# One more wait in GpSimd's queue: p2_lo after VectorE's alpha of the same pair

## The chip, the cores and the metric

The kernel runs on one core of a Trainium2 chip. The metric is the device time of one execution in microseconds (us). The core has five engines that run their own queues in order and meet only at semaphores: TensorE (PE, with its weight loads as PEld), VectorE (DVE), ScalarE (ACT), GpSimd (POOL) and SyncE (SP, which issues all the DMAs here).

## The reference

The input is a batch of 128 graphs of 128 nodes with 256 features, `x`, and their adjacency matrices `adj`. Two layers follow each other, each with a layer norm and a residual:

```python
h = jnp.maximum(_layernorm(x), 0.0)
x = x + L0(h, adj)      # w = softmax over nodes of sum(q k^T / 8 * adj); returns w * v
h = jnp.maximum(_layernorm(x), 0.0)
x = x + L1(h, adj)

# L1:
Xw = X @ Wv + bv
sj = Xw @ aw[:d, 0];  si = Xw @ aw[d:, 0]
e = leaky_relu(sj[:, None, :] + si[:, :, None] + ab[0], 0.2)
alpha = A * exp(e)
transition = alpha / (sum(alpha, -1, keepdims=True) + 1e-12)
H = 0; Xk = X
for k in range(3):
    H = H + Xk @ Wk[k] + bk[k]
    Xk = transition @ Xk
return relu(H)
```

## The kernel before

The batch is worked in 64 pairs of graphs (`G = 2`), a pair in each step of a software pipeline. All five engines walk the same steps (`over_steps`: some steps written out at both ends, between them a loop of four steps a turn), and in step s an engine works on several pairs at once: the first layer of pair s + 1 and s, the second layer's norm of pair s - 2, its attention of pair s - 3 and its propagation and output of pair s - 4. The order on each engine is that of the code; a step function tells for each engine what it does, and semaphores are waited for with the number of the step (`st.done(-3)`: as often as the pair s - 3 needs it).

Products that must have float32 accuracy are made from float32r halves: a tensor is rounded into a `_hi` part, and a `_lo` part holds what is left. ScalarE mostly writes the `_hi`, and VectorE or GpSimd subtracts for the `_lo`.

What the second layer does with a pair, in order:

- TensorE transposes the normed rows xn1 into T1 and makes p2 = h1 @ [Wk[2], attention columns] in CC (lines 585 and 590). ScalarE copies it to `p2s` (L380) and rounds it into `p2_hi` (L381).
- GpSimd adds the constants to p2's attention column, `b1` and `b2` (L297, L300); then it works out the norm's scale and shift of two other pairs (`rstd` L309, `mr` L313, `nmr` L318); then `p2_lo` = p2s - p2_hi (L324), a subtraction of 512 elements a partition, both operands in SBUF. With `vareps` (L289) at the head of the step that is all that GpSimd does in a step.
- TensorE transposes the other attention column into A (L720), ScalarE makes the exponentials `e1` and `e2` from it (L387, L388), and VectorE takes their maximum, `emax` (L537: two SBUF operands, 256 elements a partition), and multiplies it by the adjacency into `alpha`, with row sums (L544: two SBUF operands, two instructions each with a read of the accumulator).
- VectorE adds 1e-12 to the sums (`rsum1`, L549: two elements a partition) and takes the reciprocal (`rinv`, L552). Behind them in its queue stand a maximum over PSUM for the first layer (`wmax` L556), `h0_lo` of the next pair (L560: one operand in PSUM, one in SBUF) and the update of the output rows `x1s` of the pair before (L567: both operands in SBUF).
- ScalarE scales alpha by rinv into `tnat` (L353), in the next step's code. TensorE waits for h0_lo, then for tnat, and transposes tnat (L661); after that it works on the first layer and then multiplies the transposed matrix with p2_hi and p2_lo (L595).

In GpSimd's queue before, p2_lo waits only for p2_hi (and, by order, for nmr). In the profile p2_lo and p2_hi are called p_lo and p_hi, rsum1 rsum, h0_lo h_lo. alpha's semaphore is also waited for by SP, before it loads the adjacency of a later pair (L254).

Of the kernel before, what the change touches and what calls it, by code (L numbers as in the profile page):

```python
# [83 lines left out]
def over_steps(eng, pairs, step):  # L84

    last = pairs + 4
    lo, hi = 2 * RING, (pairs - 3) // RING * RING
    for s in range(FIRST, lo):
        step(Step(s // RING * RING, s % RING, pairs, True))
    with eng.Fori(lo // RING, hi // RING) as turn:  # L90
        for j in range(RING):
            step(Step(turn * RING, j, pairs, False))
    for s in range(hi, last):
        step(Step(s // RING * RING, s % RING, pairs, True))


def build(nc, x, adj2, wqk_t, wv_t, w1v_t, w1_bv, w1_aw, w1_ab, w1_wk, w1_bk, out):
# [16 lines left out]
    with ExitStack() as ctx:  # L114
# [6 lines left out]
        def sem(name):  # L121
            return ctx.enter_context(nc.semaphore(name))
# [90 lines left out]
        emax_ready, alpha_ready, rsum1_ready, rinv_ready, t_ready = (  # L213
            sem("emax_ready"), sem("alpha_ready"), sem("rsum1_ready"), sem("rinv_ready"), sem("t_ready"))
# [49 lines left out]
        @block.gpsimd  # L264
        def _(pool):

            pool.memset(ident[:, :], 0.0).then_inc(consts, 1)
            pool.wait_ge(consts, 1)
            pool.affine_select(out=ident[:, :], in_=ident[:, :], compare_op=ALU.not_equal, fill=1.0, base=0,
                               pattern=[[-1, P]], channel_multiplier=1).then_inc(consts, 1)  # L270
            pool.memset(eps_c[:, :], EPS).then_inc(consts, 1)
            pool.memset(mhalf[:, :], -0.5).then_inc(consts, 1)
            pool.memset(zero_c[:, :], 0.0).then_inc(consts, 1)
            pool.memset(slope_c[:, :], SLOPE).then_inc(consts, 1)
            pool.wait_ge(consts, 6)

            def step(st):
                if st.at(1):

                    pool.wait_ge(w_hi, 2)  # L280
                    pool.tensor_tensor(out=w01_lo[:, :, :], in0=w01_f[:, :, :], in1=w01_hi[:, :, :].bitcast(F32),
                                       op=ALU.subtract).then_inc(w_lo, 1)
                    pool.wait_ge(w_hi, 3)
                    pool.tensor_tensor(out=w2_lo[:, :, :], in0=w2_f[:, :, :], in1=w2_hi[:, :, :].bitcast(F32),
                                       op=ALU.subtract).then_inc(w_lo, 1)
                if st.has(2) or st.has(-2):

                    pool.wait_ge(mv_ready, st.stepped())
                    pool.tensor_tensor(out=vareps[:, :, :].rearrange("p l g -> p (l g)"),  # L289
                                       in0=mv[:, :, :, 1].rearrange("p l g -> p (l g)"),  # L290
                                       in1=eps_c[:, :], op=ALU.add).then_inc(vareps_ready, 1)
                if st.has(-3):

                    if st.at(3):
                        pool.wait_ge(e_const_ready, 3)
                    pool.wait_ge(p2_saved, st.done(-3))
                    pool.tensor_tensor(out=b1[:, :], in0=p2s[:, :, SI], in1=e_const[:, :].broadcast_to([P, G]),  # L297
                                       op=ALU.add).then_inc(b1_ready, 1)
                    pool.wait_ge(b1_ready, st.done(-3))
                    pool.tensor_tensor(out=b2[:, :], in0=b1[:, :], in1=slope_c[:, :],  # L300
                                       op=ALU.mult).then_inc(bias_ready, 1)
                if st.has(2) or st.has(-2):

                    if st.has(1):
                        pool.wait_ge(xn0_ready, st.done(1))
                    if st.has(-3):
                        pool.wait_ge(xn1_ready, st.done(-3))
                    pool.wait_ge(vareps_ready, st.stepped())
                    pool.tensor_tensor(out=rstd[:, :, :].rearrange("p l g -> p (l g)"),  # L309
                                       in0=vareps[:, :, :].rearrange("p l g -> p (l g)"),  # L310
                                       in1=mhalf[:, :], op=ALU.pow).then_inc(rstd_ready, 1)
                    pool.wait_ge(rstd_ready, st.stepped())
                    pool.tensor_tensor(out=mr[:, :, :].rearrange("p l g -> p (l g)"),  # L313
                                       in0=mv[:, :, :, 0].rearrange("p l g -> p (l g)"),
                                       in1=rstd[:, :, :].rearrange("p l g -> p (l g)"),
                                       op=ALU.mult).then_inc(mr_ready, 1)
                    pool.wait_ge(mr_ready, st.stepped())
                    pool.tensor_tensor(out=nmr[:, :, :].rearrange("p l g -> p (l g)"), in0=zero_c[:, :],  # L318
                                       in1=mr[:, :, :].rearrange("p l g -> p (l g)"),
                                       op=ALU.subtract).then_inc(norm_ready, 1)  # L320
                if st.has(-3):

                    pool.wait_ge(p2_hi_ready, st.done(-3))
                    pool.tensor_tensor(out=p2_lo[:, :, :], in0=p2s[:, :, 0:D], in1=p2_hi[:, :, :].bitcast(F32),  # L324
                                       op=ALU.subtract).then_inc(p2_lo_ready, 1)

            over_steps(pool, PAIRS, step)

        @block.scalar
# [441 lines left out]
```

## Time and profile before

| what | us |
|---|---|
| median of 3 runs | 682.06 |
| lowest and highest run | 679.57, 684.75 |
| span of the profiled execution | 678.2 |
| TensorE busy | 651.0 (96%) |
| VectorE busy | 597.1 (88%) |
| ScalarE busy | 502.2 (74%) |
| GpSimd busy | 210.9 (31%) |

The span runs from the first to the last instruction of the profiled execution; the time of a run holds what lies around it too. The granted clock of TensorE is 0.99 of its full 2.4 GHz over the span. Busy times of TensorE are modelled at their ends, since matmuls are pipelined, so that distances between starts say more than durations. "POOL" is GpSimd, "PEld" the loading of weights; a line such as L537 is one of the kernel.

### The profile page before, as it was taken

To read this page: it belongs to the slowest core of one execution; us is meant where nothing else is said; L and a number is where in the kernel's file an instruction comes from. 1 tells how busy PE (TensorE), PEld (TensorE's weight loads), DVE (VectorE), ACT (ScalarE), POOL (GpSimd) and SP (SyncE) were. 2 spreads that over 40 slices of the span, in tenths; PEclk is the share of its full clock that TensorE was granted. 3 is DMA by queue.
4 is the path that set the end of the run, shared out by engine and by line. 5 is a ranking of instruction groups with operands and counts; after the bars stand their busy time and mean duration, and the time that the engine had idled before them with its cause. 6 is when DMAs were issued, how large, how long until landed. Compare 5 with 4: busy or idle time off the path is not lost.

```text
span 678.2 us, 14673 instructions
## 1 busy us (share of the span) xinstructions
PE 651.0 (96%) x4272; PEld 587.6 (87%) x4272; DVE 597.1 (88%) x2190; ACT 502.2 (74%) x1220; POOL 210.9 (31%) x476
## 2 busy tenths in 40 slices
PE   8799999999999999999999999999999999999886
PEld 7689989989988988988998998898898899899765
DVE  3789998999999999999999999999999999998873
ACT  4578777777777777877877777777777787787662
POOL 3343233223223323313323322322332332332340
PEclk8999999999999999999999999999999999999997
DMA  5222222221222222222222222123222222221101
GB/s 178 63 63 79 77 88 71 78 93 62 77 93 65 74 93 77 66 89 77 76 78 89 65 77 93 62 77 93 66 74 93 77 70 85 80 76 63 48 28 36
DMA packets 54441, 52.02 MB, mean 77 GB/s; under 512 B 3731, under 2 KB 54422, under 8 KB 54422
## 3 DMA queue, kind: packets, MB, share of 16 engines
q1 hardware_dynamic: 54422, 51.79, 24.2%
q8 instruction: 9, 0.15, 0.1%
q14 instruction: 10, 0.08, 0.0%
HBM read 35.00 MB, written 16.78 MB: 76 GB/s over the span
## 4 chain that ended last, share of the span: by engine, by line
PE 52%; DVE 29%; ACT 11%; issue 4%; DMA 1%; SPq 1%; POOL 1%; DVEq 0%; ACTq 0%; POOLq 0%
PE DD L595 14%; DVE emax L537 13%; PE CC L585 9%; PE A L585 7%; ACT e L387 7%; PE A L590 6%; DVE h_lo L560 5%; DVE alpha L544 5%; PE CC L590 5%; PE T L661 4%; PE A L701 4%; ACT e L388 3%; PE A L720 2%; DVE rsum L549 2%; DVE wmax L556 2%
## 5 line engine op out<-in xcount | busy, mean ns | idle before, releaser
L289 POOL TENSOR_TENSOR vareps<-mv,eps_c 128x4 f32<-128x4 f32 x68 | 13.5, 199 | 416.5 <-DVE mv L500 416.5
L585 PE MATMUL DD<-w_hi,h_hi 128*128 128x512 f32 x256 | 106.8, 417 | 0.0
L537 DVE TENSOR_TENSOR emax<-e 128x256 f32<-128x256 f32 x64 | 87.0, 1360 | 16.1 <-ACT e L388 16.1
L585 PE MATMUL DD<-w_lo,h_hi 128*128 128x512 f32 x256 | 100.9, 394 | 0.0
L353 ACT ACTIVATE tnat<-alpha,rinv 128x128 f32<-128x128 f32 x128 | 44.5, 394 | 68.3 <-DVE rinv L552 68.3
L585 PE MATMUL A<-w_hi,h_hi 128*128 128x384 f32 x256 | 92.2, 360 | 0.0
L585 PE MATMUL A<-w_lo,h_hi 128*128 128x384 f32 x256 | 86.7, 339 | 0.0
L370 ACT ACTIVATE qkvs<-A 128x768 f32<-128x768 f32 x64 | 52.0, 812 | 45.4 <-PE A L590 45.4
L590 PE MATMUL DD<-w_hi,h_lo 128*128 128x512 f32 x256 | 80.7, 396 | 0.0
L600 PE MATMUL T<-ident,xn 128*128 128x128 f32 x512 | 77.4, 274 | 1.1 <-ACT xn L397 1.1
L324 POOL TENSOR_TENSOR p_lo<-p2s,p_hi 128x512 fp32r<-128x512 f32 x64 | 76.6, 1196 | 0.0
L397 ACT ACTIVATE xn<-x1s,nmr,rstd 128x256 f32<-128x256 f32 x128 | 71.2, 622 | 3.5 <-POOL nmr L318 3.5
L600 PEld LDWEIGHTS T<-ident,xn 128*128 128x128 f32 x512 | 61.9, 142 | 11.4 <-issue 2.7
L590 PE MATMUL A<-w_hi,h_lo 128*128 128x384 f32 x256 | 71.1, 359 | 0.5 <-DVE h_lo L560 0.5
L335 ACT ACTIVATE xn<-xs,nmr,rstd 128x256 f32<-128x256 f32 x128 | 69.3, 591 | 0.2 <-POOL nmr L318 0.2
L309 POOL TENSOR_TENSOR rstd<-vareps,mhalf 128x4 f32<-128x4 f32 x68 | 68.9, 1014 | 0.7
L585 PE MATMUL CC<-w_hi,h_hi 128*128 128x258 f32 x256 | 67.5, 286 | 0.1
L585 PE MATMUL CC<-w_lo,h_hi 128*128 128x258 f32 x256 | 67.2, 283 | 0.0
L387 ACT ACTIVATE e<-A,b 128x128 f32<-128x128 f32 x128 | 47.1, 368 | 25.4 <-PE A L720 24.8
L519 DVE TENSOR_TENSOR hb<-DD,bk_sum 128x256 f32<-128x256 f32 x128 | 53.8, 421 | 9.8 <-PE DD L595 4.1
L590 PEld LDWEIGHTS DD<-w_hi,h_lo 128*128 128x128 f32 x256 | 48.0, 188 | 11.6
L585 PEld LDWEIGHTS DD<-w_hi,h_hi 128*128 128x128 f32 x256 | 48.2, 188 | 9.8 <-DVE hb L519 0.8
(98 smaller groups left out, 1847.8 us busy)
## 6 DMA issues: line engine op xcount, KB each, us to landing
xs<-x_dram SPq DMA_DIRECT2D x64, 256.0 KB, 2.7
adjs<-adj_dram SPq DMA_DIRECT2D x64, 256.0 KB, 2.7
out_dram<-x1s SPq DMA_DIRECT2D x64, 256.0 KB, 2.2
w_f<-w_wk_dram SPq DMA_DIRECT2D x3, 256.0 KB, 4.1
w_f<-wv_t_dram SPq DMA_DIRECT2D x1, 256.0 KB, 3.9
wvt_f<-w1v_t_dram SPq DMA_DIRECT2D x1, 256.0 KB
w_f<-wqk_t_dram SPq DMA_DIRECT2D x1, 128.0 KB, 2.7
aw_f<-w_aw_dram SPq DMA_DIRECT2D x1, 2.0 KB
```

The source lines that it names most:

```text
L309: pool.tensor_tensor(out=rstd[:, :, :].rearrange("p l g -> p (l g)"), in0=vareps[:, :, :].rearrange("p l g -> p (l g)"), in1=mhalf[:, :], ...
L324: pool.tensor_tensor(out=p2_lo[:, :, :], in0=p2s[:, :, 0:D], in1=p2_hi[:, :, :].bitcast(F32), op=ALU.subtract).then_inc(p2_lo_ready, 1)
L335: last = act.activation(xn0[:, g], xs[:, st.slot(1), g], ACT.Identity, bias=nmr[:, 0, g:g + 1], scale=rstd[:, 0, g:g + 1])
L370: act.activation(qkvs[:, st.j % 2], A[:, :, 0:QKV], ACT.Copy).then_inc(qkv_saved, 1)
L387: act.activation(e1[:, g], A[:, g, 0:N], ACT.Exp, bias=b1[:, g:g + 1])
L397: last = act.activation(xn1[:, g], x1s[:, st.slot(-2), g], ACT.Identity, bias=nmr[:, 1, g:g + 1], scale=rstd[:, 1, g:g + 1])
L519: dve.tensor_tensor(out=hb[:, g], in0=DD[:, g, 0:D], in1=bk_sum[:, :], op=ALU.add).then_inc(hb_ready[g], 1)
L537: dve.tensor_tensor(out=emax[:, :, :], in0=e1[:, :, :], in1=e2[:, :, :], op=ALU.max).then_inc(emax_ready, 1)
L585: nc.tensor.matmul(out_, h_hi[:, c, g], w[:, c], start=(c == 0 and n == 0), stop=False)
L590: last = nc.tensor.matmul(out_, h_lo[:, c, g], w_hi_[:, c], start=False, stop=stop and c == C - 1)
L595: return nc.tensor.matmul(out_, t[:, g], v[:, g], start=False, stop=stop, **group)
L600: last = nc.tensor.transpose(out_[:, c, g], src[:, g, c * P:(c + 1) * P], ident[:, :])
```

## The change

One wait is put in front of p2_lo in GpSimd's queue, in every step that has one (64 in all): besides p2_hi of the pair, alpha of the same pair must be complete. No instruction that computes is added, taken away or changed.

```diff
                 if st.has(-3):
 
                     pool.wait_ge(p2_hi_ready, st.done(-3))
+                    pool.wait_ge(alpha_ready, st.done(-3))
                     pool.tensor_tensor(out=p2_lo[:, :, :], in0=p2s[:, :, 0:D], in1=p2_hi[:, :, :].bitcast(F32),
                                        op=ALU.subtract).then_inc(p2_lo_ready, 1)
```

## Rows read from the trace of the kernel before

**Rows 1.** Page, part 1: busy us (share of span) and count.

```profile
PE 651.0 (96%) x4272; PEld 587.6 (87%) x4272; DVE 597.1 (88%) x2190; ACT 502.2 (74%) x1220; POOL 210.9 (31%) x476
```

**Rows 2.** Chain of waits, one loop step: start us, us, what.

```profile
340.01 0.61 DVE h_lo L560
...
340.70 0.41 PE T L661 x2
```

**Rows 3.** Table of waits: who <- whom: us in total, times, longest us.

```profile
POOL vareps L289 <- DVE mv L500: 416.5, 68, 6.5
...
PEld T L661 <- DVE h_lo L560: 26.5, 59, 0.5
```

**Rows 4.** Timeline, TensorE, three stretches: start us, us, engine, line, instruction.

```profile
39.30 0.34 PE L585 MATMUL A<-w_lo,h_hi 128*128 128x384 f32 x1
39.48 0.38 PE L661 MATMUL T<-ident,tnat 128*128 128x128 f32 x2
...
49.00 0.34 PE L585 MATMUL A<-w_lo,h_hi 128*128 128x384 f32 x1
49.48 0.41 PE L661 MATMUL T<-ident,tnat 128*128 128x128 f32 x2
...
330.15 0.34 PE L585 MATMUL A<-w_lo,h_hi 128*128 128x384 f32 x1
330.67 0.41 PE L661 MATMUL T<-ident,tnat 128*128 128x128 f32 x2 [0.18 <-DVE h_lo L560]
```

**Rows 5.** Timeline of one loop step: GpSimd, VectorE and ScalarE around emax.

```profile
337.30 1.19 POOL L324 TENSOR_TENSOR p_lo<-p2s,p_hi 128x512 fp32r<-128x512 f32 x1
337.34 1.44 DVE L537 TENSOR_TENSOR emax<-e 128x256 f32<-128x256 f32 x1 [0.20 <-ACT e L388]
...
337.65 1.12 ACT L397 ACTIVATE xn<-x1s,nmr,rstd 128x256 f32<-128x256 f32 x2
...
339.35 0.08 DVE L544 DVE_READ_ACCUMULATOR alpha<-emax,adjs 128x1 f32 x1
339.46 0.17 DVE L549 TENSOR_SCALAR rsum<-rsum 128x2 f32<-128x2 f32 x1
...
339.67 0.17 DVE L552 RECIPROCAL rinv<-rsum 128x2 f32<-128x2 f32 x1
...
339.94 0.67 DVE L560 SCALAR_TENSOR_TENSOR h_lo<-T,h_hi 128x512 fp32r<-128x512 f32 x1
...
340.53 0.67 DVE L567 SCALAR_TENSOR_TENSOR x1s<-hb,x1s 128x512 f32<-128x512 f32 x1
```

**Rows 6.** Instructions of line 537: duration ns min/median/max, first and last start.

```profile
L537 DVE TENSOR_TENSOR emax<-e x64: 425/1437/1471, 36.1 to 667.2; 128x256 f32<-128x256 f32 x64
```

**Rows 7.** Timeline of the last steps: VectorE, then GpSimd, then ScalarE.

```profile
647.72 0.42 DVE L537 TENSOR_TENSOR emax<-e 128x256 f32<-128x256 f32 x1 [0.19 <-ACT e L388]
...
648.83 1.03 DVE L549 TENSOR_SCALAR rsum<-rsum 128x2 f32<-128x2 f32 x1
...
657.34 1.22 DVE L544 SCALAR_TENSOR_TENSOR alpha<-emax,adjs 128x128 f32<-128x128 f32 x1
...
647.74 0.46 POOL L313 TENSOR_TENSOR mr<-mv,rstd 128x4 f32<-128x4 f32 x1
...
648.59 1.25 POOL L324 TENSOR_TENSOR p_lo<-p2s,p_hi 128x512 fp32r<-128x512 f32 x1
...
648.67 1.09 ACT L397 ACTIVATE xn<-x1s,nmr,rstd 128x256 f32<-128x256 f32 x2 [0.98 <-POOL nmr L318]
```

**Rows 8.** Timeline, VectorE to GpSimd across one semaphore.

```profile
334.57 0.28 DVE L500 BATCH_NORM_AGGREGATE mv<-stats 128x2 f32<-128x6 f32 x3
...
334.92 0.20 POOL L289 TENSOR_TENSOR vareps<-mv,eps_c 128x4 f32<-128x4 f32 x1 [6.47 <-DVE mv L500]
```

**Rows 9.** Timeline of the first steps: GpSimd, then VectorE.

```profile
16.20 2.37 POOL L281 TENSOR_TENSOR w_lo<-w_f,w_hi 128x1024 fp32r<-128x1024 f32 x1
...
18.18 0.67 DVE L560 SCALAR_TENSOR_TENSOR h_lo<-T,h_hi 128x512 fp32r<-128x512 f32 x1
```

## The prediction

> **What bounds the kernel now.** First the page: TensorE is busy 96% of 678.2 us [rows 1], so a change can win only what TensorE still loses. Then the chain of waits, in the middle of the loop: in each step of about 10.04 us it leaves TensorE after the transposes of p2s, runs over ScalarE's exponentials to VectorE's emax, alpha, rsum, rinv, wmax and h0_lo, and comes back to TensorE at the transposes of tnat [rows 2]. So there is one place in a step where TensorE waits for VectorE; the table of waits counts it: T L661 waits for h_lo L560, 59 times [rows 3].
>
> How long is that wait in TensorE's own time? The matmul ends are modelled, so I read starts [rows 4]. At 39.30 a matmul of A starts and the transpose follows 0.18 us later: no wait. At 49.00 the same pair is 0.48 apart, at 330.15 it is 0.52. In the loop three of four neighbouring steps are like the first of these, one like the second, so the mean is (3 x 0.48 + 0.52) / 4 = 0.49, and TensorE loses 0.49 - 0.18 = 0.31 us a step. The steps agree: from 39.48 to 49.48 are 10.00 us and would be 9.70 had the second transpose come 0.18 after its neighbour at 49.00; the mean of the 28 steps from 49.48 to 330.67 is 10.04. So the step without the wait is 9.70, and a step has 0.34 to give: the wait, and 0.03 that TensorE takes to get going again.
>
> Why is VectorE late? The timeline of the step at 337 [rows 5]: p2_lo (shown as p_lo) starts on GpSimd at 337.30 and ends at 338.49; emax starts at 337.34 and takes 1.44, ending 0.29 after p2_lo. Unobstructed it takes 0.425, the least of its 64 times, while the median is 1.437 [rows 6]. So emax loses 1.01 us in nearly every step to p2_lo, behind which it stands: whichever of the two starts second waits. That works both ways: at 647.72 emax starts 0.02 ahead of GpSimd's mr, keeps its 0.42, and mr takes 0.46 and ends just after it [rows 7].
>
> **The change.** It removes and adds no arithmetic, only one wait in GpSimd's queue, in each of 64 steps. p2_lo now starts after alpha is complete, so nothing of GpSimd's large read lies beside emax or alpha. The wait itself costs GpSimd nothing that counts: behind p2_lo stands only the next step's vareps, and GpSimd idles 416.5 us in all, up to 6.5 at a time, waiting for mv [rows 3]; moving p2_lo's end some 1.3 us later leaves about 5. Its readers are later still: TensorE's product with p2_lo and ScalarE's next p2s come in the following step. No DMA is issued from GpSimd's queue; the adj load on SP waits for alpha and goes about 1 us earlier, which can only help.
>
> What is late next? Call t the moment at which alpha is complete; it is now 339.43 [rows 5] and becomes 338.42, 1.01 earlier. The chain behind it keeps its shape: rsum starts at t + 0.03, rinv at t + 0.24, h0_lo ends at t + 1.18 [rows 5], so at 339.60, and TensorE's transpose may start 0.09 later (340.70 after 340.01 + 0.61), at 339.69 [rows 2]. TensorE itself arrives 0.31 ahead of the old 340.70, at 340.39. So 0.70 us of slack stand where a wait was, and the whole wait goes, not the whole 1.01. The other input, tnat on ScalarE, follows xn, which ends at 338.77 [rows 5], and rinv at t + 0.41 = 338.83; two activations of about 0.35 make it 339.5: hidden too.
>
> The steady gain is therefore 59 x 0.34 = 20.1 us. In the last steps TensorE is not the bound, and three blocks lie there: one more emax (1.01), an rsum of 1.03 in place of 0.17, an alpha of 1.22 in place of 0.29 [rows 5, 7]. Together 2.8 us, so from nothing to 2.8. The rsum's is capped near 0.3, since tnat stands behind xn on ScalarE, which ends at 649.76, and needs rinv, which ended 0.21 behind rsum's 649.86, at 650.07 [rows 5, 7]. Of the others I take two thirds, as the x1s update meets p2_lo there instead: 0.3 + 1.3 = 1.6. Sum: 20.1 + 1.6 = 21.7. The profiled span becomes 678.2 - 21.7 = 656.5; the median of the runs, 682.06, lies 3.9 above the span of before, so the time is 660.4, 3.2% less.
>
> **What p2_lo meets in its new place.** It takes 1.19 and starts when GpSimd sees alpha. GpSimd starts vareps 0.07 after VectorE's mv ends [rows 8], with one wait; with two I allow up to 0.14. It then runs from t + 0.07 or t + 0.14 to about t + 1.3. Four VectorE operations lie in that time. wmax and h0_lo read at most one operand from SBUF; h0_lo at 18.18 ran beside GpSimd's w_lo in its ordinary 0.67 [rows 9], so I cost them at nothing. (Even were h0_lo held until p2_lo gives way, it would end near t + 1.9 = 340.3, still by TensorE's arrival.) The x1s update L567 reads two tensors from SBUF; it starts at t + 1.10 and so may wait 0.1 to 0.2, with nothing of TensorE's near behind it. The dangerous one is rsum, 0.17 alone: at 648.83 it started 0.24 behind a p2_lo and took 1.03 [rows 7]. But it starts at t + 0.03, at least 0.04 ahead of p2_lo, and a lead of 0.02 was enough for emax against mr. I take it as unhindered; its price if not is a rival below.
>
> The Trainium skill bears on this (SBUF — State Buffer, Who interferes with whom): VectorE and GpSimd share one port pair, held by whichever issues first, and not only instructions with two SBUF inputs take it but tensor_scalar too, in its two-port modes. That speaks against this change, since rsum is a tensor_scalar; the trace agrees that rsum is held (1.03) when it comes second. By that page alone, without the order of starts, the sum would be the second rival's; by the rows it is 21.7.
>
> **Rivals.**
> 1. rinv, a reciprocal, is held by p2_lo. No row shows one beside a large GpSimd read. It starts at t + 0.24, behind p2_lo, and would end about 0.03 after it, like rsum [rows 7], at t + 1.29 to 1.36 in place of t + 1.01 + 0.41 = t + 1.42 today. VectorE is then 0.06 to 0.13 a step earlier than now: 3.5 to 8 us, with the last steps about 7: 675. For it: rsum, as small, is held. Against: the row that is held is another operation. Chance 0.08.
> 2. The other side: rsum loses the race, and the block moves from emax to rsum. rsum would end 0.03 behind p2_lo, at t + 1.29 (p2_lo at + 0.07) to t + 1.36; now it ends at t + 1.01 + 0.20 = t + 1.21. That is 0.08 to 0.15 later a step, and TensorE's wait grows by it: 59 x 0.08 to 0.15 = 4.7 to 8.9, so 687 to 691, slower by 0.7 to 1.3%. It decides as soon as p2_lo starts before rsum does, 0.03 after alpha. Against: the 0.07 of vareps, the same in all its steady steps. Chance 0.07.
> 3. The wait goes but TensorE meets another at once, or the edit leaves emax blocked by something else. Then about 682. Against: emax's end follows p2_lo's by 0.29, and the step from 39.48 shows 9.70 possible. Chance 0.05.
>
> **How the numbers follow.** The forecast has 0.80. Its own range: the gain per step may be the bare wait, 0.28 after a little is given back (59 x 0.28 = 16.5, none at the end: 665.5), or 0.36 with all of the end (21.2 + 2.8: 658); with the runs' own spread of about 2.5 us, 656 to 667. With rival 1 the range is 656 to 675. About 1% is what a measurement here can tell from no change: faster by more has the forecast and half of rival 1 and a little of 3, 0.85; slower by more has half of rival 2, 0.04; between them 0.11.
>
> **What would show it.** emax at about 0.43 in all 64 steps and alpha at 0.29; p2_lo starting 0.07 to 0.14 after alpha's last row; rsum still 0.17 and rinv 0.17; T L661 no longer waiting for h_lo L560; the step at 9.7. An rsum or rinv of about 1 us makes the prediction wrong, and which of them says which rival it is; a step of 10.0 with a short emax and short rsum would be rival 3.

## The result, and the profile after

| | before | after |
|---|---|---|
| median of the runs, us | 682.19 (4 runs, 679.57 to 684.75) | 658.00 (4 runs, 657.29 to 659.83) |
| ratio | | 0.9656, 95% interval 0.9628 to 0.9685 |
| span of the profiled execution, us | 678.2 | 656.3 |
| mean step of the loop, us | 10.04 | 9.70 |

The kernel is 3.4% faster by the ratio, which is estimated from the runs and need not be the quotient of the two medians; the forecast was 660.4 us, in a range of 656 to 675.

The page of the kernel after: busy time by engine, and the chain that ended last by engine.

```profile
PE 638.7 (97%) x4272; PEld 590.3 (90%) x4272; DVE 554.9 (85%) x2190; ACT 509.6 (78%) x1220; POOL 214.5 (33%) x476
...
PE 93%; ACT 2%; DVE 1%; POOL 1%; SPq 1%; DMA 1%; issue 1%; POOLq 0%; DVEq 0%; ACTq 0%
```

VectorE's busy time fell by 42 us with the same instructions in it: emax takes 59.8 us less over its 64 times, x1s 10.2 more. What emax lost was waiting, counted as busy. The chain is now TensorE from one end of the loop to the other.

Instructions of single lines after: duration in ns as least/median/most, first and last start in us.

```profile
L538 DVE TENSOR_TENSOR emax<-e x64: 424/426/427, 37.1 to 645.3; 128x256 f32<-128x256 f32 x64
L545 DVE SCALAR_TENSOR_TENSOR alpha<-emax,adjs x128: 286/290/293, 37.7 to 646.1; 128x128 f32<-128x128 f32 x128
L550 DVE TENSOR_SCALAR rsum<-rsum x64: 169/169/170, 38.2 to 646.4; 128x2 f32<-128x2 f32 x64
L553 DVE RECIPROCAL rinv<-rsum x64: 166/166/167, 38.4 to 646.6; 128x2 f32<-128x2 f32 x64
L568 DVE SCALAR_TENSOR_TENSOR x1s<-hb,x1s x64: 691/782/1568, 49.3 to 653.0; 128x512 f32<-128x512 f32 x64
```

emax, whose median was 1437 [rows 6], takes 426 in every step; alpha, rsum and rinv are never held. Only x1s (0.67 before) now waits.

Timeline of one loop step after, VectorE, GpSimd and, last, TensorE at the transposes of tnat.

```profile
338.20 0.42 DVE L538 TENSOR_TENSOR emax<-e 128x256 f32<-128x256 f32 x1 [0.29 <-ACT e L389]
...
339.19 0.08 DVE L545 DVE_READ_ACCUMULATOR alpha<-emax,adjs 128x1 f32 x1
...
339.31 0.17 DVE L550 TENSOR_SCALAR rsum<-rsum 128x2 f32<-128x2 f32 x1
...
339.42 1.20 POOL L325 TENSOR_TENSOR p_lo<-p2s,p_hi 128x512 fp32r<-128x512 f32 x1 [1.30 <-DVE alpha L545]
...
339.51 0.17 DVE L553 RECIPROCAL rinv<-rsum 128x2 f32<-128x2 f32 x1
...
339.78 0.67 DVE L561 SCALAR_TENSOR_TENSOR h_lo<-T,h_hi 128x512 fp32r<-128x512 f32 x1
...
340.38 0.79 DVE L568 SCALAR_TENSOR_TENSOR x1s<-hb,x1s 128x512 f32<-128x512 f32 x1
...
340.99 0.34 PE L586 MATMUL A<-w_lo,h_hi 128*128 128x384 f32 x1
341.16 0.38 PE L662 MATMUL T<-ident,tnat 128*128 128x128 f32 x2
```

This is the step to hold against [rows 5]. p2_lo starts 0.15 behind alpha, rsum 0.04; rsum leads by 0.11. Beside p2_lo run rinv and h0_lo in their usual times, and x1s, which waits 0.12. The transpose follows its neighbour by 0.17, where it was 0.48 or 0.52 [rows 4]. h0_lo ends at 340.45, 0.71 before the transpose.

The table of waits after: who waited for whom, us in total, times, longest us.

```profile
POOL vareps L289 <- DVE mv L501: 318.7, 68, 5.5
POOL p_lo L325 <- DVE alpha L545: 77.6, 64, 2.5
...
PEld DD L596 <- POOL p_lo L325: 2.5, 3, 1.0
...
PEld T L662 <- ACT tnat L354: 1.2, 2, 0.9
```

The 59 waits of T L661 for h_lo [rows 3] are gone. GpSimd's new wait, 77.6 us, comes out of its idle time before vareps. The three waits for p_lo lie in the last steps; there p2_lo ends 0.7 us or more ahead of tt_hi, which the same matmuls wait for, so that they cost nothing.

### The profile page after: what moved, and what is told of

It is laid out like the page before. It is cut to its first block, busy times and chain, and to the rows that moved or that the text cites. A ratio compares the mean times of both kernels' runs of the same rounds, so it can differ in the third digit from the quotient of the medians.

```text
span 656.3 us, 14737 instructions
## 1 busy us (share of the span) xinstructions
PE 638.7 (97%) x4272; PEld 590.3 (90%) x4272; DVE 554.9 (85%) x2190; ACT 509.6 (78%) x1220; POOL 214.5 (33%) x476
## 4 chain that ended last, share of the span: by engine, by line
PE 93%; ACT 2%; DVE 1%; POOL 1%; SPq 1%; DMA 1%; issue 1%; POOLq 0%; DVEq 0%; ACTq 0%
PE DD L586 17%; PE DD L596 14%; PE A L586 14%; PE CC L586 9%; PE DD L591 9%; PE T L601 8%; PE A L591 7%; PE CC L591 5%; PE A L702 4%; PE A L721 2%; PE T L662 2%; PE CC L731 1%; PE T L609 1%; DMA bk_f<-w_bk_dram 1%; POOL rstd L309 1%
## 5 line engine op out<-in xcount | busy, mean ns | idle before, releaser
L325 POOL TENSOR_TENSOR p_lo<-p2s,p_hi 128x512 fp32r<-128x512 f32 x64 | 76.6, 1197 | 77.6 <-DVE alpha L545 77.6
L488 DVE TENSOR_TENSOR u_lo<-DD,u_hi 128x512 fp32r<-128x512 f32 x64 | 44.3, 692 | 17.6 <-ACT u_hi L374 17.6
L586 PEld LDWEIGHTS DD<-w_lo,h_hi 128*128 128x128 f32 x256 | 48.3, 189 | 8.6
```

The source lines that it names most:

```text
L488: dve.tensor_tensor(out=u_lo[:, :, :], in0=DD[:, :, D:2 * D], in1=u_hi[:, :, :].bitcast(F32), op=ALU.subtract).then_inc(u_lo_ready, 1)
L586: nc.tensor.matmul(out_, h_hi[:, c, g], w[:, c], start=(c == 0 and n == 0), stop=False)
```

## The experiments

Each comparison stands against the kernel before on the same chip (678.8 to 679.7 us there). A time with a ratio beside it is the median of four or five runs; one without is a single run, and what it shows rests as much on its steps and rows.

**The read alone, with no wait.** From the kernel before (the rest of p2_lo is set to zero once, at the start):

```diff
-pool.tensor_tensor(out=p2_lo[:, :, :], in0=p2s[:, :, 0:D], in1=p2_hi[:, :, :]...
+pool.tensor_tensor(out=p2_lo[:, :, 0:2], in0=p2s[:, :, 0:2], in1=p2_hi[:, :, 0:2]...
```

> The kernel before, without the new wait, but GpSimd's p2_lo covers only 2 of 256 columns of each graph (the rest of p2_lo is left out, it stays zero), so that its large read is gone and nothing waits for anything new. Theory (emax stands behind p2_lo's read, and TensorE's wait at the transposes of tnat is all that this costs): emax about 0.43 us, steps of 9.70 us, time 656 to 660 us, like the changed kernel. Rival (the new wait helps in another way, by the order or the time at which p2_lo or the adjacency load runs): emax may be short, but the steps stay near 10.0 and the time at 675 to 683 us.

657.61 us, ratio 0.9669 (0.964 to 0.9697), steps of 9.70. Its p2_lo stands where it stood, but small:

```profile
337.89 0.43 DVE L538 TENSOR_TENSOR emax<-e 128x256 f32<-128x256 f32 x1 [0.29 <-ACT e L388]
...
337.76 0.20 POOL L324 TENSOR_TENSOR p_lo<-p2s,p_hi 128x4 fp32r<-128x4 f32 x1
```

The whole gain comes without the wait, once the large read is gone. So the wait brings nothing of its own, and costs nothing that these runs show: it only moves the read.

**The same place, another operand.** From the kernel before, with e2 in free columns of PSUM:

```diff
-last = act.activation(e2[:, g], A[:, g, 0:N], ACT.Exp, ...
+last = act.activation(A[:, g, N:2 * N], A[:, g, 0:N], ACT.Exp, ...
-                      in0=e1[:, :, :], in1=e2[:, :, :],
+                      in0=e1[:, :, :], in1=A[:, :, N:2 * N],
-pe.wait_ge(exps_ready, st.done(-4))
+pe.wait_ge(emax_ready, st.done(-4))
```

> The kernel before, without the new wait, but the second exponential is written to free columns of the PSUM tile A instead of SBUF, so that emax reads one operand from SBUF and one from PSUM (TensorE's next write of A then waits for emax). p2_lo keeps its full read and its old place beside emax. Theory (what stands behind p2_lo is an instruction with two operands in SBUF): emax takes about 0.43 to 0.5 beside p2_lo, alpha's first half (two SBUF operands) now stands behind p2_lo and ends about 0.15 after it, 0.5 to 0.6 earlier in all than before, more than the 0.31 that TensorE waited: steps of 9.70, time 657 to 663 us. Rival (any VectorE instruction beside a large GpSimd read is held, or emax waits for something else): emax stays at 1.4, time 680 to 684 us.

658.56 us (one run), steps of 9.70. The timeline of one step of it:

```profile
338.37 0.42 DVE L537 TENSOR_TENSOR emax<-e,A 128x256 f32<-128x256 f32 x1 [0.26 <-ACT A L388]
338.93 0.69 DVE L544 SCALAR_TENSOR_TENSOR alpha<-emax,adjs 128x128 f32<-128x128 f32 x1
...
338.29 1.20 POOL L324 TENSOR_TENSOR p_lo<-p2s,p_hi 128x512 fp32r<-128x512 f32 x1
```

emax starts 0.08 behind a full p2_lo and is not held (0.42 in all 64 steps), and alpha's first half, the next with two operands in SBUF, is, until 0.13 after p2_lo (in 63 of 64 steps). So a GpSimd read doesn't slow VectorE as such; it holds some of its instructions, and here whether emax is one of them went by where its operand lies.

**A shorter wait.** From the kernel after:

```diff
-pool.wait_ge(alpha_ready, st.done(-3))
+pool.wait_ge(emax_ready, st.done(-3))
```

> The changed kernel, but p2_lo waits for emax of the pair instead of alpha, so that it starts 0.15 us after emax, together with alpha's first half. Theory (whichever starts second waits): emax 0.43, but alpha's second half or its first or rsum is held for about 0.9 us; TensorE has 0.62 of slack there, so about 0.3 us of wait come back in each step: 674 to 682 us. Rival (it is enough to let emax alone): alpha 0.29, time 657 to 661 us.

679.93 us (one run), steps of 10.04: all of the gain is lost. One step:

```profile
338.06 0.29 DVE L545 SCALAR_TENSOR_TENSOR alpha<-emax,adjs 128x128 f32<-128x128 f32 x1
...
338.27 1.28 DVE L545 SCALAR_TENSOR_TENSOR alpha<-emax,adjs 128x128 f32<-128x128 f32 x1
...
338.06 1.35 POOL L325 TENSOR_TENSOR p_lo<-p2s,p_hi 128x512 fp32r<-128x512 f32 x1 [0.56 <-DVE emax L538]
```

emax is short, alpha's first half wins and its second half is held for 0.99 us, in 62 of 64 steps. p2_lo must stand behind the last of the pair of instructions, not behind the first.

**rsum loses its lead.** From the kernel after, one spare instruction ahead of rsum (its two tensors, `spare` and `still`, take 1,048 bytes a partition, and `still` is set once at the start):

```diff
                     last.then_inc(alpha_ready, 1)
+                    dve.bn_stats(out=spare[:, :], in_=still[:, :])
                     dve.wait_ge(alpha_ready, st.done(-3))
                     dve.tensor_scalar(out=rsum1[:, :], in0=rsum[:, :], scalar1=TINY, ...
```

> The changed kernel with one VectorE instruction more in each step, statistics of 256 constant elements into a spare tile (about 0.37 to 0.4 us, one SBUF operand), between alpha and rsum. rsum then starts about 0.4 us behind alpha, after p2_lo (0.145 behind alpha). Theory (rsum needs what p2_lo holds and loses when it starts second): rsum about 1 us, ending 1.37 us behind alpha instead of 0.20; 1.17 late less 0.62 of slack gives a wait of 0.55 in each step: 688 to 696 us, slower than the kernel before. Rival (the order of starts doesn't matter to rsum): 0.4 us stay within the slack, rsum 0.17, time 657 to 661 us.

695.96 us (one run), steps of 10.24, slower than the kernel before. One step:

```profile
335.77 0.42 DVE L552 BATCH_NORM_STATS2 spare<-still 128x6 f32<-128x256 f32 x1
336.11 1.12 DVE L554 TENSOR_SCALAR rsum<-rsum 128x2 f32<-128x2 f32 x1
...
336.00 1.20 POOL L327 TENSOR_TENSOR p_lo<-p2s,p_hi 128x512 fp32r<-128x512 f32 x1 [1.29 <-DVE alpha L548]
```

rsum starts 0.11 behind p2_lo, in place of 0.11 ahead of it, and takes 1.12 in place of 0.17 (1.10 to 1.12 in all 64 steps). That is the second rival, made true.

**The same instruction where it doesn't touch that lead.** The line of the spare instruction moved behind rinv, once, and three times:

> The changed kernel with the same extra VectorE instruction as in the run before (statistics of 256 constant elements, about 0.4 us), but behind rinv and ahead of wmax and h0_lo, so that rsum keeps its lead over p2_lo and only h0_lo comes 0.4 us later. Theory (TensorE is the bound now and has 0.62 us of slack at the transposes of tnat): steps of 9.70, time 656 to 660 us as without it; with the 696 of the run before this shows that there the order of starts cost the time and not the instruction. Rival (VectorE's chain still sets the step): 0.4 x 59 = 24 us more, about 682 us.

655.45 us, ratio 0.9651 (0.9618 to 0.9684), steps of 9.65. The instruction is hidden: the 40 us between this and the run of 696 us come of the order of two starts, rsum's and p2_lo's. One step:

```profile
337.81 0.17 DVE L553 TENSOR_SCALAR rsum<-rsum 128x2 f32<-128x2 f32 x1
337.93 1.19 POOL L327 TENSOR_TENSOR p_lo<-p2s,p_hi 128x512 fp32r<-128x512 f32 x1 [1.32 <-DVE alpha L548]
...
338.10 0.41 DVE L557 BATCH_NORM_STATS2 spare<-still 128x6 f32<-128x256 f32 x1
```

> The same with three of the extra instructions behind rinv, about 1.1 us. Theory (slack of 0.62): 1.1 less 0.62 is a wait of 0.48 at the transposes, with 0.03 to get going, in 59 steps: 30 us more, 683 to 692 us. Rival (the slack is larger than 1.1, or h0_lo is not what TensorE waits for): 657 to 661 us.

678.57 us (one run), steps of 10.01: the wait at the transposes is back, but less of it than expected: a step is 0.31 longer, not 0.51, and the time lies 4 us below the range. One step, VectorE and the weight load of the transposes:

```profile
341.38 1.06 DVE L558 BATCH_NORM_STATS2 spare<-still 128x6 f32<-128x256 f32 x3
...
342.55 0.67 DVE L566 SCALAR_TENSOR_TENSOR h_lo<-T,h_hi 128x512 fp32r<-128x512 f32 x1
...
343.27 0.20 PEld L667 LDWEIGHTS T<-ident,tnat 128*128 128x128 f32 x2 [0.39 <-DVE h_lo L566]
```

From rinv's start (341.30) to h0_lo's are 1.25 us, in the kernel after 0.27: the three instructions delay h0_lo by 0.98, not 1.1. And the 0.62 of slack in the expectation (the 0.71 between h0_lo's end and the transpose, less the 0.09 that lies there even without slack) holds for the one step in four in which emax starts 0.1 later, as at 338.20 above; in the other three there is 0.1 more. So the slack is 0.69 on the mean, and 0.98 less 0.69 is 0.29: with the 0.03 to get going, the 0.31 that a step grew by.

**rsum one element at a time.** From the run of 696 us:

```diff
-dve.tensor_scalar(out=rsum1[:, :], in0=rsum[:, :], scalar1=TINY, ...
+for g in range(G):
+    last = dve.tensor_scalar(out=rsum1[:, g:g + 1], in0=rsum[:, g:g + 1], scalar1=TINY, ...
```

> The run of 696 us again (extra instruction between alpha and rsum, so that rsum starts behind p2_lo), with rsum's one instruction of two elements a partition split into two of one element each. Theory (a tensor_scalar of an even number of elements takes the port that p2_lo holds, one of a single element does not, as wbias of one element beside a GpSimd read took its usual 0.13 us in the kernel before): rsum about 0.15 to 0.2 each and not held, 0.5 us late in all, within the slack: 657 to 661 us. Rival (every tensor_scalar is held, or every small instruction behind p2_lo): rsum about 1.1 again, 692 to 698 us.

655.83 us (one run), steps of 9.65: 40 us back from splitting an instruction in two. One step:

```profile
338.27 0.42 DVE L552 BATCH_NORM_STATS2 spare<-still 128x6 f32<-128x256 f32 x1
338.50 1.20 POOL L327 TENSOR_TENSOR p_lo<-p2s,p_hi 128x512 fp32r<-128x512 f32 x1 [1.33 <-DVE alpha L548]
338.61 0.20 DVE L555 TENSOR_SCALAR rsum<-rsum 128x1 f32<-128x1 f32 x2
```

Both start 0.1 and more behind p2_lo, and neither is held. The Trainium skill has a reason that fits (VectorE: DVE Perf Modes, Mode 2×_2P): a one-source instruction such as tensor_scalar, from SBUF to SBUF, can read its tensor through both read ports at once, if the outermost dimension that is longer than one is even (or odd and the same in source and destination). By the section that the prediction names (SBUF — State Buffer, Who interferes with whom), an instruction with one SBUF input contends with GpSimd only in such a mode. The traces agree: 1.12 us with two elements, 0.13 to 0.15 each with one; the ports themselves stand in no trace.

**Again, and without resting on the lead.** The kernel after once more, and with rsum in two instructions:

> The changed kernel itself once more, on one chip with the run below. The two runs with spare VectorE work off the path showed steps of 9.65 us where the changed kernel's own profile showed 9.70. If that came of the chip (on which the kernel before had 678.75 too), the changed kernel may show 9.65 or 9.70 as the chip has it, and the one below the same; if the extra instruction made it, the changed kernel stays at 9.70 on any chip. Time 654 to 660 us.

> The changed kernel with rsum in two instructions of one element each, which don't stand behind p2_lo, so that the change no longer rests on rsum's lead of 0.1 us. Theory: no difference now, since the lead holds in all steps: same step and same time as the changed kernel within 0.4%, 654 to 660 us. Rival (the extra instruction and its 0.06 us cost something): 4 us more.

657.98 us (ratio 0.968, 0.9662 to 0.9698) and 657.0 us (0.9672, 0.9656 to 0.9688), both with steps of 9.70: no difference, as rsum's lead of 0.11 holds in all 64 steps without the split. Both ran on another chip than the two runs with steps of 9.65, so they don't tell whether those came of the chip; the next two, on the chip of those, do.

**Space alone.** The kernel after, with unused tensors among the others; first the run with `spare` and `still`, then one with space elsewhere:

```diff
         carrier = sb("carrier", [P, 1])
+        spare = sb("spare", [P, 6])
+        still = sb("still", [P, D])
```

> The changed kernel with two unused SBUF tensors of 24 and 1024 bytes a partition behind carrier, and not one instruction more. The three runs that had these two tensors and an extra instruction showed the 512-column matmuls of DD 0.230 us apart, every other run 0.233. If the place of the tensors behind them makes this, here too: 0.230, steps of 9.65, time 654 to 657 us. If the extra VectorE instruction made it: 0.233, steps of 9.70, 657 to 659 us.

> The changed kernel with 56 unused bytes a partition ahead of the weights and 48 behind carrier, so that the weights and the halves of h start at other places than in any run so far (by the sizes, multiples of 32 bytes). If the place of tensors sets the pace of the matmuls: a pace other than 0.233, in either direction, 645 to 665 us; if it does not: 0.233, 9.70, 657 to 659 us.

654.8 us (0.9653, 0.9609 to 0.9696) with steps of 9.65, and 657.1 us (0.9667, 0.9636 to 0.9698) with 9.70. The first and the last transposes of tnat of 59 steps, first with the two unused tensors, then in the kernel after:

```profile
48.71 0.38 PE L664 MATMUL T<-ident,tnat 128*128 128x128 f32 x2
...
608.61 0.38 PE L664 MATMUL T<-ident,tnat 128*128 128x128 f32 x2
```

```profile
50.17 0.38 PE L662 MATMUL T<-ident,tnat 128*128 128x128 f32 x2
...
612.76 0.38 PE L662 MATMUL T<-ident,tnat 128*128 128x128 f32 x2
```

559.90 / 58 = 9.653 against 562.59 / 58 = 9.700. So it was neither the chip nor the instruction: 1,048 bytes a partition that nothing uses make the loop 2.7 us shorter, as the run with the spare instruction hidden had it. Most of that lies in the 512-column matmuls into DD, 0.230 us apart on the mean in place of 0.233. The intervals of the ratios overlap, so that the times alone don't settle it; the steps do. The median is the lowest seen here, but the runs with the hidden instruction (655.45) and with rsum split (655.83), which have the same space, can't be told from it.

## Why the prediction was right

**What bounds the kernel.** Right. The one wait of TensorE was worth 0.34 us a step, and the step without it is 9.70, as read off the single step at 39.48 that had no wait. From the transposes at 49.48 [rows 4] to those at the loop's end, in the timeline of the kernel before,

```profile
631.88 0.41 PE L661 MATMUL T<-ident,tnat 128*128 128x128 f32 x2
```

58 steps took 582.40 us; after, 562.59: 0.342 less a step.

**emax stands behind p2_lo.** Shown, and in two ways that don't use the wait: with the read gone, and with emax's operand in another memory. What is held here are instructions with two operands from SBUF (emax, alpha, x1s) and rsum, and whichever starts second waits. Shorter by 1.01, the chain gave TensorE 0.34: the rest became slack (forecast 0.70; 0.71 in three steps of four, 0.62 in the fourth), which the run with three spare instructions used up.

**What p2_lo meets in its new place.** Right. p2_lo starts 0.145 behind alpha, just above the 0.14 allowed for two waits. Five VectorE operations run beside it, not four: the count left out rinv, which stands only in the first rival. h0_lo and wmax run beside it at no cost. x1s waits 0.11 in the median step, as forecast, and up to 0.9 in the last steps (1568 ns), where nothing stands between rinv and it and where the prediction had the two meet.

**The first rival (rinv is held)** fell in the changed kernel's own trace: rinv starts 0.09 behind p2_lo and takes 0.166 in all 64 steps. **The second (rsum is held)** is real as a mechanism, and 0.11 us away. The order of starts was read rightly, but its price was set low: 4.7 to 8.9 us above the kernel before, where the run with the spare instruction stood 16.6 above it (695.96 against 679.37). rsum ended 1.36 us behind alpha there (median of 64; in the step shown 337.23, with alpha 0.145 ahead of p2_lo's 336.00), at the edge of the 1.29 to 1.36 forecast. A step is 0.20 longer than before, 11.9 us in 59 steps: 0.15 of it is rsum's later end, and the other 0.05 stays open. Of what is left, most lies at the start and in the last steps, which the rival did not price. **The third** did not come.

**The sum** of 656.5 for the span met 656.3, partly by two misses that cancel. The 59 steps gave 20.1, as forecast; the last steps gave 2.8 in place of 1.6, and the start, up to the first transposes of tnat, took 1.0 more (40.47 in place of 39.48) where nothing was forecast. The chain at the start runs over a load of the output's constants `bk`, which took 4.48 us to land in place of 3.73, with no part in the change. The excess at the end fits TensorE's clock. The columns of this view are the stretch, its length, then for PE, PEld, DVE, ACT and POOL the busy us and count, the granted clock, the DMA share and GB/s; first the kernel before, then after.

```profile
657.00:661.00 4.00, 2.64 (x14) 1.62 (x12) 3.15 (x9) 2.65 (x6) 1.41 (x2) 1.00 0.07 25
661.00:665.00 4.00, 4.00 (x21) 3.97 (x22) 1.14 (x3) 0.84 (x2) 0.00 (x0) 0.59 0.13 45
```

```profile
636.00:640.00 4.00, 3.45 (x17) 2.32 (x16) 2.95 (x9) 3.23 (x9) 2.28 (x4) 1.00 0.00 0
640.00:644.00 4.00, 3.80 (x26) 3.23 (x26) 1.99 (x5) 1.74 (x4) 0.38 (x2) 1.00 0.20 70
```

Before, TensorE was busy 2.64 of 4 us, and in the next stretch, now busy throughout, most of the time was granted the lower of the two levels (0.59 on the mean), so that the matmuls of CC there start 0.21 to 0.22 us apart in place of 0.12; the step that holds them took 9.46 in place of 8.53. After, with 3.45 of 4 busy, the clock stayed at the full 2.4 GHz, one of its two levels (the other is 1.2). That the shorter alpha, which leaves TensorE less idle there, kept the clock up is the likely reading, not one that was tried alone.

**The time** came out 2.4 below the forecast because the 3.9 us between span and median were taken to lie around every execution. The profiled execution after has a time of 658.15 and a span of 656.3, 1.85 apart; by the same distance the one of before, with its span of 678.2, would have taken about 680 (an estimate), below the median of 682.06. That term of the sum was mis-sized by 2. (The forecast's own range has a slip too: its upper end is 665.5 + 2.5 = 668, not 667.)

## What to carry to other kernels

When a VectorE instruction is several times longer than its size explains, compare it with its own shortest case and look at what GpSimd started just ahead of it: here the time was a wait that is counted as busy. Moving the GpSimd read behind the VectorE instructions on the path is worth only what the bound engine lost there, and what stands next behind the moved read has to be checked, down to instructions of two elements. If a gain rests on a lead of 0.1 us, take away what is raced for (here rsum a single element at a time, or emax with an operand in PSUM), so that a later edit doesn't turn it round.

## What the runs showed of the hardware

- A tensor_scalar of two elements a partition was held for 0.93 to 0.95 us behind a GpSimd read, the same work as two instructions of one element not at all, and a reciprocal of two elements that started 0.09 us behind such a read not either (0.166 us, 64 of 64).
- With VectorE and GpSimd starting together (both at 338.06, waiting on emax; VectorE ahead by 0.012 us at most in 62 of 64 steps), VectorE's two instructions in a row did not both win: the first kept its 0.29, the second was held for 0.99.
- The pace of TensorE's matmuls depends a little on where tensors lie in SBUF: 9.65 us a step with 1,048 unused bytes a partition behind `carrier`, ahead of most of the activations; 9.70 as they lay, and with 56 unused bytes ahead of the weights and 48 behind `carrier`. The matmuls into DD were 0.230 us apart on the mean in all four runs with the 1,048 bytes, on two chips, and 0.233 in the kernel after. With 1,096 bytes there (three spare instructions) they were 0.233 apart, with the 56 and 48 bytes 0.234. Which operand does it, and by which boundary, stays open.
